# One exponential of 1024 columns for the two shared score banks

**Profiler page.** One profiled execution on the slowest core, in us unless ns is written; L12 is line 12 of the kernel. 1 busy time (PEld: TensorE's weight loads), 2 busy tenths in 40 slices (PEclk: granted clock), 3 DMA queues, 4 the chain that ended last, 5 costly groups with the idle time before them and its releaser, 6 DMA issues.

```text
span 1435.7 us, 38288 instructions
## 1 busy us (share of the span) xinstructions
PE 1222.9 (85%) x15776; PEld 823.0 (57%) x15776; DVE 1336.9 (93%) x1166; ACT 701.0 (49%) x1342; POOL 999.8 (70%) x808
## 2 busy tenths in 40 slices
PE   5998888888888888888888888888888888888886
PEld 3465555555555555555555555555555555555554
DVE  4547999999999999999998999999999999999996
ACT  2524555555555555555554555555554555555553
POOL 3506777777777777777776777777777777777774
PEclk9998999999999999999999999999999999999998
DMA  2410000000011000000011000000011000000000
GB/s 68 88 65 10 33 32 27 25 25 31 31 40 48 32 32 23 24 31 31 25 42 52 26 24 31 31 27 22 29 37 58 29 29 31 31 23 24 31 24 9
DMA packets 32979, 47.75 MB, mean 33 GB/s; under 512 B 14368, under 2 KB 18592, under 8 KB 32928
## 3 DMA queue, kind: packets, MB, share of 16 engines
q1 hardware_dynamic: 32352, 45.95, 9.3%
q10 hardware_dynamic: 576, 1.06, 0.3%
HBM read 26.03 MB, written 4.19 MB: 21 GB/s over the span
## 4 chain that ended last, share of the span: by engine, by line
PE 46%; ACT 24%; DVE 16%; issue 13%; DMA 1%; DVEq 0%; SPq 0%; ACTq 0%
PE context_bank L817 14%; ACT ex L476 13%; PE normalizers L827 13%; DVE mx L617 10%; PE scores L761 8%; ACT ex L470 8%; PE scores L791 5%; DVE ex L633 3%; ACT ex L473 2%; PE scores L743 1%; DVE normalizers L625 1%; PE scores L736 1%; DVE normalizers L622 1%; DMA x_sb<-x 1%; PE context_bank L725 1%
## 5 line engine op out<-in xcount | busy, mean ns | idle before, releaser
L633 DVE TENSOR_TENSOR ex<-ex,normalizers 128x2048 f32<-128x2048 f32 x256 | 585.3, 2286 | 8.8
L617 DVE TENSOR_REDUCE mx<-scores 128x128 bf16<-128x2048 f32 x256 | 584.5, 2283 | 7.9 <-PE scores L761 7.9
L385 POOL TENSOR_TENSOR hid<-ex 128x512 f32<-128x512 f32 x256 | 325.9, 1273 | 362.1 <-ACT ex L473 335.1
L761 PE MATMUL scores<-q_st,k_st 72*128 72x128 bf16 x4096 | 363.0, 222 | 174.7 <-ACT ex L476 139.4
L761 PEld LDWEIGHTS scores<-q_st,k_st 72*128 72x128 bf16 x4096 | 233.0, 98 | 386.3 <-ACT ex L470 137.3
L393 POOL TENSOR_TENSOR hid<-hid 128x512 f32<-128x512 f32 x256 | 326.6, 1276 | 20.1
L388 POOL TENSOR_TENSOR hid<-ex 128x512 f32<-128x512 f32 x256 | 324.3, 1267 | 0.0
L827 PE MATMUL normalizers<-hid,ident 128*128 128x128 f32 x2048 | 288.5, 284 | 5.1 <-DVE ex L633 5.1
L452 ACT ACTIVATE ln_z<-normalizers 128x128 f32<-128x128 f32 x256 | 71.1, 278 | 448.3 <-PE normalizers L827 448.3
L817 PE MATMUL context_bank<-ex,v_st 128*32 128x128 f32 x8192 | 278.4, 277 | 2.7 <-DVE ex L633 2.7
L791 PE MATMUL scores<-mx,neg_ident 128*128 128x512 bf16 x1024 | 267.8, 384 | 6.5 <-issue 3.0
(11 more groups left out here) (114 smaller groups left out, 271.4 us busy)
## 6 DMA issues: line engine op xcount, KB each, us to landing
k_st<-k_parts SPq DMA_DIRECT2D x64, 288.0 KB
v_st<-v_pad SPq DMA_DIRECT2D x64, 256.0 KB, 2.4
q_st<-q_parts SPq DMA_DIRECT2D x48, 96.0 KB
k_parts<-k_parts_sb SPq DMA_DIRECT2D x12, 128.0 KB, 2.2
q_parts<-q_parts_sb SPq DMA_DIRECT2D x12, 128.0 KB, 2.2
x_sb<-x SPq DMA_DIRECT2D x4, 256.0 KB, 5.9
out<-hid SPq DMA_DIRECT2D x4, 256.0 KB, 2.4
w_sb<-w ACTq DMA_DIRECT2D x1, 640.0 KB, 7.7
```

Source lines behind the costliest of these rows:

```text
L385: pool.tensor_tensor(sum2[:, j % 2, 0, :], e[:, 1024:1536], e[:, 1536:2048], ALU.add).then_inc(s_pair, 1)
L617: dve.tensor_reduce(mx[:, par, :], all_heads(par), AX.X, ALU.max).then_inc(s_m, 1)
L633: dve.tensor_tensor(e, e, r, ALU.mult).then_inc(s_p, 1)
L761: ins = pe.matmul(dst[:, P * i:P * i + P], k_st[:, (k // QS) % 2, 4 * g + i, :], q_st[:, k % QS, 4 * g + i, :], start=(i == 0), stop=True, ...
```

**Timings so far.**

- median of three runs: 1438.35 us
- the profiled execution, its own time: 1437.51 us
- its span in the profile: 1435.7 us
- VectorE busy: 1336.9 us (93%)
- TensorE busy: 1222.9 us (85%)
- GpSimd busy: 999.8 us (70%)
- ScalarE busy: 701.0 us (49%)
- mean granted TensorE clock: 0.988 of full speed

**Computes.**

```python
scores = jnp.einsum('bhqd,bhkd->bhqk', Q, K) * scale
attn = jax.nn.softmax(scores, axis=1)              # over the 16 heads
context = jnp.einsum('bhqk,bhkd->bhqd', attn, V)
...
x = x + attention(layernorm(x)) + ffn(layernorm(x))   # ffn: 8 experts, top 2, and a shared one
```

**Modification.** The exponentials of the two shared banks, until now two ScalarE instructions of 512 columns with a semaphore each from TensorE and a semaphore each back, become one instruction of 1024 columns. It waits for one semaphore, raised by the subtraction of bank 3, and raises one, on which GpSimd and the shared scores of the next unit wait.

```diff
-        s_sub2 = sem("shared_scores_shifted_2")
-        s_sub3 = sem("shared_scores_shifted_3")
+        s_sub23 = sem("shared_scores_shifted")
         s_sub01 = sem("own_scores_shifted")
-        s_e2 = sem("exp_of_shared_2")
-        s_e3 = sem("exp_of_shared_3")
+        s_e23 = sem("exp_of_shared_banks")
...
+        shared_heads = ps_s[:, 2:4, :].rearrange("p b n -> p (b n)")
...
-                pool.wait_ge(s_e2, u + 1)
-                pool.wait_ge(s_e3, u + 1)
+                pool.wait_ge(s_e23, u + 1)
...
-                act.wait_ge(s_sub2, u + 1)
-                act.activation(e[:, 1024:1536], bank[bank_of(2, par)], ACT.Exp, scale=SCALE
-                               ).then_inc(s_e2, 1)
-                act.wait_ge(s_sub3, u + 1)
-                act.activation(e[:, 1536:2048], bank[bank_of(3, par)], ACT.Exp, scale=SCALE
-                               ).then_inc(s_e3, 1)
+                act.wait_ge(s_sub23, u + 1)
+                act.activation(e[:, 1024:2048], shared_heads, ACT.Exp, scale=SCALE).then_inc(s_e23, 1)
...
-                minus_max(2).then_inc(s_sub2, 1)
-                minus_max(3).then_inc(s_sub3, 1)
+                minus_max(2)
+                minus_max(3).then_inc(s_sub23, 1)
                 minus_max(0)
                 minus_max(1).then_inc(s_sub01, 1)
...
-                    pe.wait_ge(s_e2, u + 1)
+                    pe.wait_ge(s_e23, u + 1)
                     scores(j + 1, 2)
-                    pe.wait_ge(s_e3, u + 1)
                     scores(j + 1, 3).then_inc(s_sc, 1)
```

**Predicted.** Two almost tied loops, VectorE's at 5.06 us a unit and TensorE with ScalarE's at about 4.99, bound the kernel. A hand-over 0.17 us later, less 0.07 slack, adds 0.10 us: 256 x 0.10 = 26 us, or 1464 us, range 1446 to 1479.

**Effect.** Run time went up by 2.4%.

The changed kernel takes 1471.85 us (median of four runs, 1469.58 to 1472.11) against 1438.57 us for the kernel before: 33.3 us slower. The ratio on record is 1.0236, with a 95% interval of 1.0209 to 1.0263. The forecast was 1464 us with a range of 1446 to 1479.

The account below looks back on a forecast made before the run.

Parts of the forecast that it names:

- Two loops almost tied: Steady unit of 5.06 us: VectorE's loop sets it, the loop of TensorE and ScalarE alone needs about 4.99 us.
- the longest-waiting instruction of VectorE: VectorE's maximum, said to be kept from starting for only 7.9 us in 256 units.
- About 0.07 us of slack in the TensorE and ScalarE loop: Per steady unit, read from a late TensorE: 2.51 us from own scores to next subtraction, against 2.58 normally.
- Hand-over to the own banks 0.17 us later: On ScalarE, the own exp starts 1.57 us after the subtractions begin, against 1.40 before the change.
- 0.22 us for one more subtraction: Fused exponential waits for one more subtraction, so starts near 0.65 us after the subtractions start, against 0.43.
- what one call instead of two gives back, 0.05 us: On ScalarE, own exp starts 0.92 us behind the fused call, against 0.97 behind the first of two calls.
- The semaphores don't matter: Joined semaphores between TensorE, ScalarE and GpSimd: the prediction's sum gives them no term of their own.
- The sum, 256 units x 0.10 us = 26 us: Whole kernel: each unit grows by 0.17 us less the slack, 0.10 us, giving 1464 us.
- VectorE adds nothing: Shared scores complete near 704.76 us, ahead of the maximum, which has to start by about 705.19.
- The other outcome that the prediction weighed: TensorE's order has 0.24 us of true slack, all is absorbed, 1438 us; chance within half a per cent 0.14.
- the quicker hand-over: On ScalarE, a condition of the no-slowdown case: the fused call hands over in 0.86 us, against 0.92 forecast.

**Why the prediction was right, and which term was short.**

**The main cause.** The kernel is slower because the exponential of 1024 columns waits until the second subtraction has ended, and TensorE, ScalarE and TensorE again form a loop with almost no slack: subtraction, exponentials, own scores, normalizer sums, context, next subtraction. The first exponential starts 0.64 us after the subtractions instead of 0.43, the exponential of the own banks 1.56 us instead of 1.40, and the unit takes 5.14 us instead of 5.06. With this late start alone, and the two calls of 512 columns kept, the kernel took 1495.1 us, and its units 5.21 us. (Its time also holds losses of 1.4 to 1.7 us at ten places where TensorE's clock fell; the 5.21 us are from units at full clock.) The prediction had this mechanism; of its sum, one term was left out.

**Two loops almost tied, VectorE's at 5.06 us and that of TensorE and ScalarE just under it: right.** VectorE's did set the pace. When half of the context matmuls were moved into TensorE's wait in the kernel before, shortening the other loop, the time stayed at 1440.2 us. A small reading was wrong: the maximum, idle for 7.9 us in 256 units, was called the longest-waiting instruction of VectorE, but its other three groups have 8.4 to 8.8 us on the page. All are small, so nothing hangs on it.

**About 0.07 us of slack in the TensorE and ScalarE loop: right.** It was read from a unit in which TensorE had come late by itself. The changed kernel's units of 5.14 us are 0.15 longer than that loop's 4.99, of which 0.08 shows. A delayed unit of the kernel before is followed by one of 4.99 us, too.

**Hand-over to the own banks 0.17 us later: right, 0.16 measured.** The forecast had it from 0.22 us for one more subtraction, less what one call instead of two gives back, 0.05 us. Both parts were measured apart: the start moved by 0.21 us, and one call hands over after 0.92 us where two take 0.97. The Trainium skill, page "ScalarE: Activation LUTs", section "What ACT_TABLE_LOAD costs", puts an activation with immediate operands at 186 ns plus 0.833 ns a column and the overlap of successive ones at about 93 ns. By that, an estimate, 512 columns take 613 ns and 1024 take 1039 ns. The traces agree within 3%, with 597 and 1017 to 1030 ns and an overlap of about 0.10 us.

**The semaphores don't matter: right.** With only the return joined, the kernel took 1441.3 us, a ratio of 1.0005.

**The sum, 256 units x 0.10 us = 26 us: short by 7 us.** It took the steady unit for all units and put nothing for the boundaries. The step itself was a little less than 0.10 us (5.145 - 5.06 = 0.085, or 22 us), so the term that it had was 4 us too large, which by luck hides a part of what it lacked. What the sum left out is that the slack of the kernel before had a use. Once in a body of eight units (two key tiles), ahead of the first own scores of the next body, TensorE starts 0.27 us after the end of the exponential instead of 0.05; the profile names no releaser, and why it does was not looked into. Before, the following units won most of that back. The delay in the chain of waits of the kernel before:

```profile
307.91 0.27 issue
308.18 0.62 PE scores L761 x8
```

The starts of the own exponentials from there on, in its timeline:

```profile
312.08 1.03 ACT L476 ACTIVATE ex<-scores 128x1024 f32<-128x1024 f32 x1
317.07 1.03 ACT L476 ACTIVATE ex<-scores 128x1024 f32<-128x1024 f32 x1
322.10 1.03 ACT L476 ACTIVATE ex<-scores 128x1024 f32<-128x1024 f32 x1
...
357.62 1.03 ACT L476 ACTIVATE ex<-scores 128x1024 f32<-128x1024 f32 x1
```

And behind a boundary of the changed kernel:

```profile
314.31 1.02 ACT L471 ACTIVATE ex<-scores 128x1024 f32<-128x1024 f32 x1
319.68 1.02 ACT L471 ACTIVATE ex<-scores 128x1024 f32<-128x1024 f32 x1
324.82 1.02 ACT L471 ACTIVATE ex<-scores 128x1024 f32<-128x1024 f32 x1
329.97 1.02 ACT L471 ACTIVATE ex<-scores 128x1024 f32<-128x1024 f32 x1
...
361.14 1.02 ACT L471 ACTIVATE ex<-scores 128x1024 f32<-128x1024 f32 x1
```

Before, the delayed unit (its own scores, at 308.18, start after 0.27 us of issue time) is followed by units of 4.99 and 5.03 us. After, the delayed one takes 319.68 - 314.31 = 5.37 us and the next two 5.14 and 5.15: nothing is won back. The key tile in the middle of the body adds another 0.07 us now (one unit of 5.21) and 0.01 before. A body of eight units was 357.62 - 317.07 = 40.55 us, which is 8 x 5.06 + 0.07. It is now 361.14 - 319.68 = 41.46, which is 8 x 5.145 + 0.30. So the 33.3 us are about 22 us for the longer units, 7 us (32 x 0.23) for the boundaries, and 4 us ahead of the units and in the first units of a query block, which were not tried apart. In that last part the change is not the only cause: in the profiled execution the granted clock of TensorE was 0.50 from 126 to 130 us, and the unit there took 7.12 us against 5.73 before; with only the return joined it took 7.22 us, and that kernel's time was unchanged.

**VectorE adds nothing, because the shared scores stay ahead of its maximum: right in the changed kernel, but it looked at one input alone.** The other input of VectorE, the reciprocal, comes later too. When half of the context matmuls were moved so that TensorE's loop was short again, the kernel with the fused exponential fell from 1471.9 to 1451.9 us, with ordinary units of 5.06 us. It didn't reach the 1440.2 us of the same move with two exponentials. There the reciprocal came 0.06 us ahead of its reader with one call and 0.18 us ahead with two, and at tile boundaries VectorE waited for it. The changed kernel has this path as well: in its steady unit VectorE goes on 2.27 us after the maximum started, where 2.20 is usual, and that is hidden under the longer loop. That the reciprocal makes up most of the 11.6 us between these two kernels was read from the traces, not shown by a run.

**The other outcome that the prediction weighed, that the 0.24 us for which the weight loader stands idle are slack and absorb everything: it didn't come, and was rightly held the less likely.** (With 0.24 us of slack the forecast 0.17 us would have been absorbed too; the quicker hand-over that the prediction added to it wasn't needed.) In the changed kernel the loader still stands idle for 0.20 us ahead of the subtractions, though the maximum had been ready for 0.24 us. The context matmuls ahead of them are recorded from 301.44 to 302.52, past the start of that load at 302.45. So here most of the loader's gap was no slack; why the loader keeps it was not tried.

**What to carry to other kernels.**

Joining two instructions saves busy time, and that alone was worth nothing here: ScalarE, at 49%, was on the critical loop for its latency. What counted was when its first input was complete and when its last output was, and a joint call waits for the later of its inputs. Slack that looks unused in a steady unit may be paying for delays elsewhere, so take a whole period with its boundaries before multiplying by the number of units. And when one loop is relieved, look for the next path over the same late result.

**What the runs showed of the hardware that was not expected.**

- The clock of TensorE fell to the lower of its two levels in steady work. With the late start alone, whose units are 5.21 us, the granted clock was 0.50 from 570 to 572 us, just after TensorE had waited 0.82 us for the exponential at a boundary. The normalizer sums took 1.87 us instead of 1.11. Ten boundaries or block starts of that profiled execution were 1.4 to 1.7 us longer. In the changed kernel no ordinary boundary was. The wait alone doesn't decide it: the kernel before also waited 0.82 us at a boundary, at 715.32 us, and its clock stayed at 1.00; what does was not tried. The Trainium skill, page "TensorE: Matmul & The Clock Gate", section "Part 1: The HAM clock gate", says that "the default state is throttled, and activity releases the throttle"; the trace agrees in that the clock was lower behind a stretch with long waits.
- A releaser named by the profile can be one that had long been done: the loader's 0.20 us were put down to a maximum that had ended 0.24 us before.
